# Attention by graph: one burst of twelve heads' scores, and outputs of the graph ahead beside both groups of transposes

## The edit

The scores of a graph come in one burst of twelve, in an order that takes the four row groups in turn, ahead of the graph's even unit before it. The outputs of unit v - 2 go beside the transposes of unit v, one after one, for every v; before, both units of a graph had their outputs in the next even unit, one beside and one behind the transposes. Fills get other places, and VectorE another order of its scores, copies and finish.

```diff
--- before.py
+++ after.py
@@ -61,14 +61,15 @@
 
 FIRST_FILLS = [(0, what) for what in ("T0", "T1", "T2", "T3", "M0", "M1", "M2", "M3", "M4", "M5")]
 FILLS_BEFORE = [(n, f"{what}{g}") for g in range(GROUP) for n, what in ((0, "V"), (1, "T"))]
-FILLS_AFTER = {2 * k: [(1, f"M{2 * k}"), (1, f"M{2 * k + 1}")] for k in range(MIXES // 2)}
-FILLS_AFTER |= {MIXES + 2 * g: [(1, f"V{g}")] for g in range(GROUP)}
-OUTPUTS_IN = {2 * (n * GROUP + g) + 2: [(n, g, s) for s in range(SETS)] for n in range(HALVES) for g in range(GROUP)}
-
-OUTPUTS_IN |= {UNITS - 1 + s: [(HALVES - 1, GROUP - 1, s)] for s in range(SETS)}
+FILLS_AHEAD = {SETS * k: [(1, f"M{2 * k}")] for k in range(1, MIXES // 2)}
+FILLS_AFTER = {0: [(1, "M0")], 1: [(1, "M1")]} | {SETS * k: [(1, f"M{2 * k + 1}")] for k in range(1, MIXES // 2)}
+FILLS_AFTER |= {MIXES + 2 * (g + 1): [(1, f"V{g}")] for g in range(GROUP)}
+OUTPUTS_IN = {v + SETS: (v // SETS // GROUP, v // SETS % GROUP, v % SETS) for v in range(UNITS)}
 RING = FIRST_FILLS + FILLS_BEFORE
-for unit_nth in range(UNITS + 1):
-    RING += [(n, f"O{g}") for n, g, s in OUTPUTS_IN.get(unit_nth, []) if s == 0]
+for unit_nth in range(UNITS + SETS):
+    RING += FILLS_AHEAD.get(unit_nth, [])
+    if unit_nth in OUTPUTS_IN and unit_nth % SETS == 0:
+        RING.append((OUTPUTS_IN[unit_nth][0], f"O{OUTPUTS_IN[unit_nth][1]}"))
     RING += FILLS_AFTER.get(unit_nth, [])
 
 
@@ -490,10 +491,7 @@
                     for k in range(MIXES):
                         fill(0, f"M{k}")
                     fill(*FILLS_BEFORE[0])
-                    for v in range(SETS):
-                        begin_scores(v)
-                        for i in range(ROWS * TILES):
-                            head_score(v, i)
+                    head_scores(0)
                     for item in FILLS_BEFORE[1:]:
                         fill(*item)
 
@@ -523,21 +521,18 @@
                                        hT_group(t, c), start, stop)
                 last.then_inc(head_value_in_psum if what[0] == "V" else qk_in_psum, 1)
 
-            def begin_scores(v):
-                n, g, tiles = unit(v)
+            def head_scores(graph_nth):
+                n, g = graph_nth // GROUP, graph_nth % GROUP
                 pe.wait_ge(qk_ready, n * MIXES + MIXES)
-                if v >= SETS:
-
-                    pe.wait_ge(heads_ready, (v - SETS + 1) * TILES)
-
-            def head_score(v, i):
-                n, g, tiles = unit(v)
-                c, j = i // TILES, tiles[i % TILES]
-                rows = slice(j * HEAD, (j + 1) * HEAD)
-                last = pe.matmul(head_bank[j][:, c * NODES:(c + 1) * NODES], qkT[rows, n, 0, c, g, :],
-                                 qkT[rows, n, 1, c, g, :], start=True, stop=True)
-                if i == ROWS * TILES - 1:
-                    last.then_inc(heads_in_psum, 1)
+                if graph_nth:
+
+                    pe.wait_ge(heads_ready, graph_nth * ROW_TILES)
+                for c in range(ROWS):
+                    for j in range(ROW_TILES):
+                        rows = slice(j * HEAD, (j + 1) * HEAD)
+                        last = pe.matmul(head_bank[j][:, c * NODES:(c + 1) * NODES], qkT[rows, n, 0, c, g, :],
+                                         qkT[rows, n, 1, c, g, :], start=True, stop=True)
+                last.then_inc(heads_in_psum, 1)
 
             def transpose_prob(v, i):
                 n, g, tiles = unit(v)
@@ -570,28 +565,23 @@
             def attention():
                 of_unit = ROWS * TILES
                 for v in range(UNITS):
-                    if v + SETS < UNITS:
-                        begin_scores(v + SETS)
-                        for i in range(of_unit):
-                            head_score(v + SETS, i)
-                    outputs = OUTPUTS_IN.get(v, [])
-                    beside_transposes, after_transposes = outputs[:1], outputs[1:]
-                    for heads in beside_transposes:
+                    if v % SETS == 0 and v + SETS < UNITS:
+                        head_scores(v // SETS + 1)
+                    for item in FILLS_AHEAD.get(v, ()):
+                        fill(*item)
+                    heads = OUTPUTS_IN.get(v)
+                    if heads:
                         begin_outputs(*heads)
                     for i in range(of_unit):
                         transpose_prob(v, i)
-                        for heads in beside_transposes:
-                            output(*heads, i)
-                    for heads in after_transposes:
-                        begin_outputs(*heads)
-                        for i in range(of_unit):
+                        if heads:
                             output(*heads, i)
                     for item in FILLS_AFTER.get(v, ()):
                         fill(*item)
-                for heads in OUTPUTS_IN[UNITS]:
-                    begin_outputs(*heads)
+                for v in range(UNITS, UNITS + SETS):
+                    begin_outputs(*OUTPUTS_IN[v])
                     for i in range(of_unit):
-                        output(*heads, i)
+                        output(*OUTPUTS_IN[v], i)
 
 
             pe.wait_ge(built, 7)
@@ -778,6 +768,8 @@
                     take(*FILLS_BEFORE[2 * g + 1])
                     head_exponent(g // TILES, (g % TILES,))
                 for v in range(UNITS):
+                    for item in FILLS_AHEAD.get(v, ()):
+                        take(*item)
                     take_probsT(v)
                     if v + SETS < UNITS:
                         head_exponent(v + SETS)
@@ -1123,7 +1115,7 @@
 
             def take_head_scores(v):
                 n, g, tiles = unit(v)
-                wait_ahead(dve, waits_passed, (edge_bias_ready, 1), (heads_in_psum, v + 1))
+                wait_ahead(dve, waits_passed, (edge_bias_ready, 1), (heads_in_psum, v // SETS + 1))
                 for part, j in enumerate(tiles):
                     for c in range(ROWS):
                         last = dve.tensor_tensor_reduce(scores[:, g % 2, c * ROW_TILES + j, :],
@@ -1167,12 +1159,13 @@
                         take_head_scores(g)
                     take_hT_low(FIRST_A + 1, g)
                 for v in range(UNITS):
+                    if v % SETS == 0 and v + SETS < UNITS:
+                        take_head_scores(v + SETS)
                     take_probsT(v)
-                    if v + SETS < UNITS:
+                    if v % SETS and v in OUTPUTS_IN:
+                        finish(*OUTPUTS_IN[v][:2])
+                    if v % SETS and v + SETS < UNITS:
                         take_head_scores(v + SETS)
-                    for n, g, s in OUTPUTS_IN.get(v, []):
-                        if s == SETS - 1:
-                            finish(n, g)
                 finish(1, GROUP - 1)
 
             def first_norm(pair):
```

## The computation

```python
def _L3_gnn_ref(input_graph, adj, Wq, bq, Wk, bk, Wv, bv, beta):
    ...
    q = _split_heads(input_graph @ Wq + bq)
    k = _split_heads(input_graph @ Wk + bk)
    v = _split_heads(input_graph @ Wv + bv)
    scores = jnp.einsum('bhqd,bhkd->bhqk', q, k) / jnp.sqrt(jnp.asarray(HD, input_graph.dtype))
    adj_e = adj[:, None, :, :]
    scores = scores + beta * adj_e
    scores = jnp.where(adj_e > 0, scores, jnp.asarray(-9000000000000000.0, scores.dtype))
    probs = jax.nn.softmax(scores, axis=-1)
    out = jnp.einsum('bhqk,bhkd->bhqd', probs, v)
    return out.transpose(0, 2, 1, 3).reshape(input_graph.shape[0], input_graph.shape[1], D)
...
h = jnp.maximum(_layernorm(x, axis=-1), 0.0)
x = x + _L3_gnn_ref(h, adj, ...)
```

## The kernel as it stood

| | us |
|---|---|
| median of 3 runs | 407.31 |
| profiled execution, its own time | 409.12 |
| span of its slowest core | 406.8 |
| PE busy in the span | 383.2 (94%) |
| DVE busy | 312.1 (77%) |
| ACT busy | 162.3 (40%) |
| POOL busy | 96.9 (24%) |
| chain that ended last, share of PE | 64% |
| same, share of DVE | 20% |

### One profiled run, no edit

The page is one execution under the profiler, slowest core; times in us unless marked ns, Lnnn a source line. Parts: engine busy times, 40 slices in busy tenths (PEclk is TensorE's granted clock), DMA queues, the critical chain, the costliest instruction groups (busy, mean ns, idle before and its releaser), DMA issues.

```text
span 406.8 us, 6563 instructions; the slowest of 8 cores (401.2 to 406.8 us)
## 1 busy us (share of the span) xinstructions
PE 383.2 (94%) x2264; PEld 337.3 (83%) x2264; DVE 312.1 (77%) x1020; ACT 162.3 (40%) x367; POOL 96.9 (24%) x161
## 2 busy tenths in 40 slices
PE   5799999998979999999899999999999989999995
PEld 4699888896779889899589688798896878889885
DVE  2758989888977888899858699797797964558672
ACT  2225333334212024134454523344225376667570
POOL 2101581693220220671661000000101180000000
PEclk9599999999989999999999999999999999999995
DMA  7999611000110101111000004000000000000101
GB/s 213 271 282 214 121 51 42 19 0 8 56 56 3 56 0 27 38 53 32 28 0 2 1 2 137 39 0 2 0 2 0 0 2 2 19 22 22 39 21 39
DMA packets 9039, 19.54 MB, mean 48 GB/s; under 512 B 1584, under 2 KB 5808, under 8 KB 8880
## 3 DMA queue, kind: packets, MB, share of 16 engines
q1 hardware_dynamic: 9008, 19.14, 16.5%
HBM read 17.57 MB, written 1.57 MB: 47 GB/s over the span
## 4 chain that ended last, share of the span: by engine, by line
PE 64%; DVE 20%; POOL 5%; ACT 4%; issue 3%; DMA 3%; SPq 1%; DVEq 0%; POOLq 0%
PE bank L109 16%; PE bank L110 15%; PE bank L111 15%; PE bank L565 5%; PE bank L550 4%; PE bank L537 3%; DMA raw_weights<-in_weights 3%; DVE weights_low L930 2%; DVE proj L845 2%; DVE hT L830 2%; DVE stats L899 2%; DVE h L893 2%; DVE features L838 2%; PE bank L324 1%; PE bank L352 1%
## 5 line engine op out<-in xcount | busy, mean ns | idle before, releaser
L109 PE MATMUL bank<-weights_high,hT 128*128 128x384 f32 x288 | 101.8, 353 | 7.6 <-DVE hT L830 5.0
L111 PE MATMUL bank<-weights_high,hT 128*128 128x384 f32 x288 | 98.3, 341 | 0.0
L110 PE MATMUL bank<-weights_low,hT 128*128 128x384 f32 x288 | 98.2, 341 | 0.0
L109 PEld LDWEIGHTS bank<-weights_high,hT 128*128 128x128 f32 x288 | 55.6, 193 | 11.1 <-DVE hT L830 6.8
L110 PEld LDWEIGHTS bank<-weights_low,hT 128*128 128x128 f32 x288 | 55.6, 193 | 0.5
L111 PEld LDWEIGHTS bank<-weights_high,hT 128*128 128x128 f32 x288 | 55.3, 192 | 0.0
L845 DVE TENSOR_TENSOR proj<-bank,directed_bias 128x384 f32<-128x384 f32 x72 | 39.4, 553 | 16.9 <-PE bank L111 16.8
L633 ACT ACTIVATE hT<-bank 128x384 fp32r<-128x384 f32 x48 | 21.4, 490 | 57.2 <-PE bank L324 57.1
L109 PE MATMUL bank<-hT,weights_high 128*128 128x512 f32 x108 | 42.8, 397 | 0.7 <-DVE hT L830 0.6
L110 PE MATMUL bank<-hT,weights_high 128*128 128x512 f32 x108 | 42.1, 390 | 0.0
L111 PE MATMUL bank<-hT,weights_low 128*128 128x512 f32 x108 | 42.1, 389 | 0.0
(11 more groups left out here) (122 smaller groups left out, 748.7 us busy)
## 6 DMA issues: line engine op xcount, KB each, us to landing
raw_weights<-in_weights SPq DMA_DIRECT2D x18, 576.0 KB, 4.0
out<-features SPq DMA_DIRECT2D x8, 192.0 KB, 1.9
directed_bias<-in_directed_bias SPq DMA_DIRECT2D x1, 1152.0 KB, 16.2
features<-in_x SPq DMA_DIRECT2D x4, 192.0 KB, 5.2
features<-in_x SPq DMA_DIRECT2D x1, 768.0 KB, 13.7
directed_bias<-in_directed_bias SPq DMA_DIRECT2D x1, 576.0 KB, 12.8
directed_gamma<-in_directed_gamma SPq DMA_DIRECT2D x1, 576.0 KB, 15.5
directed_beta<-in_directed_beta SPq DMA_DIRECT2D x1, 576.0 KB, 12.8
```

Of the source, the lines that this page charges most:

```text
L109: pe.matmul(out, left[0], right[0], start=start, stop=False)
L110: pe.matmul(out, left[0], right[1], start=False, stop=False)
L111: return pe.matmul(out, left[1], right[0], start=False, stop=stop)
```

## Measured

New time over old: 1.0764, so slower.

The kernel takes 438.81 us (median of 4 runs; 407.53 before, beside it): ratio 1.0764, 95% interval 1.0723 to 1.0804. It is slower by 31 us. One run on each side fell in a second, slower state of the chip (471.45 and 448.56 us) and is left out of the ratio; without them the medians are 438.0 and 407.3. The profiled slowest core is core 6, with a span of 435.6 us against 406.8, and PE busy 392.0 us (90%) against 383.2 (94%). In the kernel after, the scores are L533, the transposes L545, the outputs L560, the products of the fills L110 to L112; on VectorE the reads of scores are L1121 and L1128, the copy L1133, finish L1140, L1142 and L1148.

A forecast was written before the change was run, and what follows sets the result against it. The prediction took TensorE to set the pace in the attention stage. From 407.3 us it took 4.5 for shorter work and added 20 for idle time and 7 for the clock: about 429 us, range 419 to 443.

The forecast's parts named there:

- The ring between TensorE and VectorE: Attention stage: each burst waits until VectorE has read all scores of the graph before; 3.9 us a gap, 19.5 us in all.
- Further waits: TensorE also idles at units 2 and 15, under 1 us more.
- The work saved: TensorE in attention: bursts of 1.3 us in place of 1.74 save 3 us, outputs beside transposes 1.5 us; 4.5 us less.
- The clock: Gaps ahead of the bursts endanger TensorE's clock: estimated 1.5 us for each of five gaps, 7 us.
- Half the clock over much of the stage: Attention stage: if the clock is at half over much of it, the kernel takes over 440 us.
- The sum: Whole kernel: 407.3 - 4.5 + 20 + 7, about 429 us.
- The strongest other side: VectorE reaches second-half scores before TensorE ends its odd unit, hiding the idle time: 403 us; chances 0.02 faster, 0.04 within 2%.

## Review

### Why the prediction was right in direction, and which terms of it were off

The main cause of the 31 us is the wait that the burst brings, in two parts of about equal size. TensorE idles ahead of each burst until VectorE has read all scores of the graph before: 18.5 us of waits in six places that did not exist. And in and behind those gaps its clock falls to half, which costs another 19 us: with spare matmuls in the gaps, and every wait left in place, the kernel took 419.8 us where the change took 438.8. Shorter work on TensorE gives back only some 9 us.

- **The ring between TensorE and VectorE.** A burst of twelve heads' scores writes all four banks, so TensorE waits for VectorE, and VectorE for TensorE. The prediction read it from the two programs: four banks in one burst, the second half of the scores read last, behind copy and finish, and nothing queued on TensorE. It put each gap at 3.9 us and the five at 19.5. The trace has five of 3.7 us and a small one, 18.5 in all. Right. With finish moved behind the scores in VectorE's order the waits came to 11.5 us and the kernel to 426.0 us.
- **Further waits, put at under 1 us, at units 2 and 15 (a unit is half the heads of one graph).** The one at unit 2 was 0.35 us, but two waits of 1.28 us came that it had not sized, for the outputs of the last two graphs, whose bank the finish of the graph before still reads: TensorE starts at 418.11 and 427.75, 0.1 us after VectorE has read the bank. Against the 1.1 us that the kernel before idles, that adds 1.5 us. With 18.5 the idle time comes to 20 us, as forecast.
- **The work saved, put at 4.5 us.** This term was too small, and neither of its two estimates, 1.3 us a burst and 0.2 us a graph for outputs beside transposes, was worked out from a row. One graph's scores, transposes and outputs took TensorE 5.7 us before and took it 4.4 us after at the full clock, which makes 9 us over seven graphs. The burst of scores went from 1.74 to 0.88 us, not to 1.3, and outputs beside transposes save 0.45 us a graph, not 0.2: six transposes alone take 0.81 us and six outputs alone about 1.35, the two groups one beside the other 1.71. The chain of waits of the kernel before, less the fill that begins at 381.74, gives 383.38 - 376.02 - 1.64 = 5.72 us from one half burst of scores at 376.02 to the same of the next graph (L537 is the scores, L550 the transposes, L109 the fill):

```profile
376.88 0.81 PE bank L550 x6
...
381.74 0.26 PE bank L109
...
383.38 0.87 PE bank L537 x12
```

  And the chain of the kernel with spare matmuls gives 369.97 - 365.57 = 4.40 us, with all of it at full clock and no fill between (L537 is the burst, L1137 VectorE's copy behind the last transpose):

```profile
365.57 0.95 PE bank L537 x24
...
369.97 0.56 DVE probsT L1137
```

- **The clock, put at 1.5 us a gap and 7 us in all.** This is the term that failed in size: it was 19 us. The prediction took the loss as something paid once behind each gap, between two stretches at full clock. But the clock came back late or not at all: from 366.62 to 378.35 us, a stretch of one burst, transposes and outputs without a fill, the granted clock was 0.50 throughout, and in the next two, 0.62 on average, it was back only some 1 us ahead of the next gap. "Half the clock over much of the stage", which it named as the way over 440 us, is close to what happened; what held the time under 440 was the work saved.
- **The sum.** 407.5 - 9 + 20 + 19 = 437.5 against 438.8 measured. The forecast's own terms come to 429.8. The two misses, 4.5 us too little saved and 12 us too little lost, partly cancel, and in part it is luck that the time still fell inside 419 to 443.
- **The strongest other side,** that VectorE reaches the scores before TensorE is through with its odd unit, did not come: VectorE itself waits 3.3 us for TensorE ahead of each copy.

The burst is what brings the loss: put alone into the kernel before it took 441.7 us, and with the burst alone undone in the changed kernel the time was 418.7 us. The rest of the change, which is left there, still costs 11 us: 5 are small waits, and 6 are the clock, which was 0.54 over ten microseconds. The prediction had no such term, and why the clock falls there is open. The two losses (35 us for the burst alone, 11 for the rest alone) don't add up to the 31; both put much of the same stretch at half the clock.

The Trainium skill tells in "TensorE: Matmul & The Clock Gate", under HAM oscillation, of a kernel whose wait comes back in every round, so that each round starts at the low clock. The trace of the change agrees: behind each of the five long gaps the burst takes 1.66 or 1.67 us, and with spare matmuls in the gaps it takes 0.95. What no run here separates is whether a gap must be filled as such, or whether the transposes and outputs between gaps, thin work, lack something that the spare matmuls supply.

### What to carry to other kernels

Before two bursts are merged into one that writes every buffer, ask who empties the last of them and what that engine does first: double buffering was worth more here than the 6 us that the burst takes off the scores, since undoing the burst alone brought 20 us. Price a gap that comes back in each round twice, once as idle time and once as TensorE's clock over all the work between gaps; spare matmuls in the gap tell the two apart in one run. TensorE was busy for 94% of the span, and still shorter work on it lost time, since it had nothing queued while it waited.

### What the runs showed of the hardware

- The clock fell behind waits shorter than the 3.7 us of the change. In the kernel with the burst alone the first gap of 2.4 us (from 341.1 to 343.5) brought it to 1.2 GHz. With the burst undone it fell at about 369 us, after waits of 0.4, 0.5 and 0.6 us, in a stretch in which TensorE did only half bursts of scores, transposes and outputs.
- It held at 2.4 GHz through rounds with 0.8 us idle, when 24 records of 128 columns filled the rest of the gap.
- It came back behind fills that ran without a break: with the burst undone, nine products at half the clock (376.33 to 379.3) were followed by a half burst at 0.87 us, the full clock's time.
- Twenty-four records on four row groups took 0.88 us, as long as twelve on two: the gain from more row groups was whole, 37 ns a record against 72.
